# Attention order: the value product in two halves of 256 queries

### What does this kernel compute?

```python
q = (x @ Wq).reshape(b, s, 2 * H, hd)          # H = 16, hd = 4, s = 1024, b = 2
k = (x @ Wk).reshape(b, s, 2 * H, hd)
v = (x @ Wv).reshape(b, s, H, 2 * hd)
q = rope(q).transpose(0, 2, 1, 3) * scaling
k = rope(k).transpose(0, 2, 1, 3)
v = v.transpose(0, 2, 1, 3)
scores = jnp.einsum('bhqd,bhkd->bhqk', q, k)
probs = jax.nn.softmax(scores, axis=-1)
probs = probs.reshape(b, H, 2, s, s)
w = probs[:, :, 0] - lam * probs[:, :, 1]
attn = jnp.einsum('bhqk,bhkd->bhqd', w, v)
```

### What does the change do?

Each value product of a step is cut in two halves of 256 queries. The first half stands behind the second score matmul of the next step, the second half behind the fourth; the first half of step 0 of a phase stands at the end of step 1. The shift of the next phase's queries and the turning of outputs now stand between the third and the fourth score product. The evacuation of PVp stands ahead of the first exponential of step 1 instead of ahead of its third.

```diff
 OUT_STEP = 3
+EVAC_AT = (1, 0)
...
-            sp.wait_ge(pv_step, 2 * KT * (g - GB + 1))
+            sp.wait_ge(pv_step, 4 * KT * (g - GB + 1))
...
-        def outputs(p, k):
+        def outputs(p, k, half):
             g = p // 2
             pe.wait_ge(st_taken, ST_AT["exp", p, k, ORDER[k % 2][3]] + 1)
             if k == 0 and p:
                 pe.wait_ge(pv_evac, p)
+            q = slice(C // 2 * half, C // 2 * (half + 1))
             for aa in range(4):
                 v0 = (NB * NH * k + 2 * g + aa // 2) * VD
-                ins = pe.matmul(PV[RH * aa:RH * (aa + 1), :], Vw[:, v0:v0 + RH],
-                                E[(KT * p + k) % NE][:, aa, :], start=(k == 0), stop=(k == KT - 1))
+                ins = pe.matmul(PV[RH * aa:RH * (aa + 1), q], Vw[:, v0:v0 + RH],
+                                E[(KT * p + k) % NE][:, aa, q], start=(k == 0 and half == 0), stop=(k == KT - 1),
+                                skip_group_check=True)
             ins.then_inc(pv_step, 1)
...
-            if p and k == OUT_STEP:
-                turn_outputs(p - 1)
             maps = ORDER[k % 2]
             scores(p, k, maps[0])
...
             scores(p, k, maps[1])
             if more:
                 max_scores(n, 1)
-            if k == KT - 1 and p + 1 < PHASES:
-                shifted_queries(p + 1)
+            if s and k != 1:
+                outputs(*divmod(s - 1, KT), 0)
             scores(p, k, maps[2])
             if more:
                 max_scores(n + 1, 0)
+            if k == KT - 1 and p + 1 < PHASES:
+                shifted_queries(p + 1)
+            if p and k == OUT_STEP:
+                turn_outputs(p - 1)
             scores(p, k, maps[3])
             if more:
                 max_scores(n + 1, 1)
+            if k == 1:
+                outputs(p, 0, 0)
             if s:
-                outputs(*divmod(s - 1, KT))
+                outputs(*divmod(s - 1, KT), 1)
...
-            act.wait_ge(pv_step, KT * (p + 1))
+            act.wait_ge(pv_step, 2 * KT * (p + 1))
...
-                act.wait_ge(pv_step, s - NE + 1)
+                act.wait_ge(pv_step, 2 * (s - NE + 1))
...
                 for m, aa in enumerate(ORDER[k % 2]):
-                    if k == KT - 1 and m == 2 and p + 1 < PHASES:
+                    if k == KT - 1 and m == 3 and p + 1 < PHASES:
                         take_shifted(p + 1)
-                    if p and k == 1 and m == 2:
+                    if p and k == OUT_STEP and m == 3:
+                        take_outputs(p - 1)
+                    if p and (k, m) == EVAC_AT:
                         evacuate(p - 1)
                     exponentials(p, k, aa)
```

More of the change, by code:

```diff
@@ L65, in st_order @@
         for k in range(KT):
-            if p and k == OUT_STEP:
-                yield "out", p - 1, 0, 0
             for m, aa in enumerate(ORDER[k % 2]):
-                if k == KT - 1 and m == 2 and p + 1 < PHASES:
+                if k == KT - 1 and m == 3 and p + 1 < PHASES:
                     yield "shift", p + 1, 0, 0
+                if p and k == OUT_STEP and m == 3:
+                    yield "out", p - 1, 0, 0
                 yield "exp", p, k, aa
@@ L773, in _ @@
                 max_scores(n + 1, 1)
+            if k == 1:
+                outputs(p, 0, 0)
             if s:
-                outputs(*divmod(s - 1, KT))
+                outputs(*divmod(s - 1, KT), 1)
             if (p, k) == VEC_AT:
                 turn_vectors()
-        outputs(PHASES - 1, KT - 1)
+        for half in range(2):
+            outputs(PHASES - 1, KT - 1, half)
         turn_outputs(PHASES - 1)
@@ L1125, in _ @@
             for k in range(KT):
-                if p and k == OUT_STEP:
-                    take_outputs(p - 1)
                 for m, aa in enumerate(ORDER[k % 2]):
-                    if k == KT - 1 and m == 2 and p + 1 < PHASES:
+                    if k == KT - 1 and m == 3 and p + 1 < PHASES:
                         take_shifted(p + 1)
-                    if p and k == 1 and m == 2:
+                    if p and k == OUT_STEP and m == 3:
+                        take_outputs(p - 1)
+                    if p and (k, m) == EVAC_AT:
                         evacuate(p - 1)
```

### What did one profiled run look like?

One profiled execution on the slowest core, in us unless ns is written; L12 is line 12 of the kernel. 1 busy time (PEld: TensorE's weight loads), 2 busy tenths in 40 slices (PEclk: granted clock), 3 DMA queues, 4 the chain that ended last, 5 costly groups with the idle time before them and its releaser, 6 DMA issues.

```text
span 1245.2 us, 18625 instructions
## 1 busy us (share of the span) xinstructions
PE 1002.0 (80%) x6184; PEld 412.0 (33%) x6185; DVE 924.2 (74%) x1420; ACT 764.6 (61%) x1563; POOL 210.7 (17%) x207
## 2 busy tenths in 40 slices
PE   5699989898889899898989885369999283868990
PEld 2222222222222222222222224346666262645660
DVE  6898989898888989898988876725555569363334
ACT  2278888888888888888888884224444451621333
POOL 8300000000000000000000000632222241063662
PEclk9689999999999999999999997559999695978995
DMA  4489920000000000000000004811111210011433
GB/s 150 157 196 215 162 39 14 14 1 13 14 6 8 13 14 1 13 14 14 1 13 1 1 1 149 249 37 35 38 34 31 70 36 1 1 33 40 121 87 102
DMA packets 76817, 66.59 MB, mean 53 GB/s; under 512 B 9386, under 2 KB 66111, under 8 KB 76743
## 3 DMA queue, kind: packets, MB, share of 16 engines
q1 hardware_dynamic: 70647, 53.91, 17.9%
q0 software_dynamic: 6096, 11.71, 3.2%
HBM read 34.93 MB, written 33.04 MB: 55 GB/s over the span
## 4 chain that ended last, share of the span: by engine, by line
PE 55%; ACT 17%; DVE 12%; issue 8%; POOL 3%; DMA 3%; SPq 1%; ACTq 0%; DVEq 0%; POOLq 0%
PE PVp L743 21%; ACT E L1121 14%; PE ST L733 14%; PE SM L864 6%; PE SM L1035 3%; POOL xslots L584 2%; DVE mx L1407 2%; PE ST L1045 2%; PE ST L718 2%; DVE XS L1488 1%; PE PVp L881 1%; ACT PVs L1100 1%; DVE stats L1473 1%; DVE U L1646 1%; PE SM L957 1%
## 5 line engine op out<-in xcount | busy, mean ns | idle before, releaser
L1407 DVE TENSOR_REDUCE mx<-SM 128x1 f32<-128x1024 f32 x512 | 602.6, 1219 | 73.5 <-PE SM L691 61.3
L1121 ACT ACTIVATE E<-ST 128x512 f32<-128x512 f32 x1024 | 537.2, 604 | 98.3 <-PE ST L733 95.2
L733 PE MATMUL ST<-Q,KG 64*128 64x512 bf16 x1024 | 314.1, 383 | 51.1 <-ACT E L1121 33.3
L691 PE MATMUL SM<-KG,QG 64*128 64x512 bf16 x1024 | 341.9, 392 | 5.6 <-DVE mx L1407 4.0
L743 PE MATMUL PVp<-E,Vw 128*32 128x512 f32 x2048 | 272.9, 604 | 20.7 <-ACT PVs L1100 20.6
L584 POOL DMA_INDIRECT xslots<-XI,idx x64 | 63.5, 992 | 801.5 <-DVE idx L1560 781.7
L733 PEld LDWEIGHTS ST<-Q,KG 64*128 64x128 bf16 x1024 | 76.1, 94 | 359.7 <-ACT E L1121 324.3
L691 PEld LDWEIGHTS SM<-KG,QG 64*128 64x128 bf16 x1024 | 75.2, 94 | 66.0 <-DVE mx L1407 58.6
L1642 DVE TENSOR_TENSOR A<-SM,B 128x512 f32<-128x512 f32 x39 | 27.0, 691 | 69.2 <-PE SM L864 69.2
L1227 ACT ACTIVATE A<-A 128x512 f32<-128x512 f32 x39 | 24.6, 631 | 78.0 <-DVE A L1642 78.0
L743 PEld LDWEIGHTS PVp<-E,Vw 128*32 128x32 f32 x2048 | 41.3, 108 | 80.8 <-issue 50.5
(11 more groups left out here) (311 smaller groups left out, 1097.6 us busy)
## 6 DMA issues: line engine op xcount, KB each, us to landing
xslots<-XS SPq DMA_DIRECT2D x4, 2064.0 KB, 34.3
xslots<-XS SPq DMA_DIRECT2D x1, 3096.0 KB, 14.0
QG<-qrows SPq DMA_DIRECT2D x64, 48.0 KB
KG<-krows SPq DMA_DIRECT2D x64, 48.0 KB
XE<-xslots SPq DMA_DIRECT2D x39, 64.5 KB, 1.8
VF<-xslots SPq DMA_DIRECT2D x16, 129.0 KB, 2.6
orows<-XS POOLq DMA_DIRECT2D x4, 512.0 KB, 8.7
W1A<-in_W1a SPq DMA_DIRECT2D x8, 256.0 KB, 6.9
```

The costliest lines, as they stand in the source:

```text
L691: ins = pe.matmul(SM[n % 2][:, C * h:C * (h + 1)], QG[g % GB][r, P * qt:P * (qt + 1)], KG[g % GB][r, aa % 2, C * h:C * (h + 1)], start=Tru ...
L733: pe.matmul(bank[:], KG[g % GB][r, aa % 2, P * k:P * (k + 1)], Q2[p % 2][r, :], start=True, stop=True).then_inc(st_ready, 1)
L1121: act.activation(E[s % NE][:, aa, :], ST[n % 3][:], ACT.Exp).then_inc(st_taken, 1)
L1407: dve.reduce_max(mx[p % 2][:, m // 4, aa:aa + 1], SM[n % 2][:], AX).then_inc(sm_taken, 1)
```

### How long did it take before?

| what | value |
|---|---|
| time, median of 3 runs | 1253.38 us |
| the profiled execution: time, span | 1247.02 us, 1245.2 us |
| busy in the span: TensorE, VectorE, ScalarE | 80%, 74%, 61% |
| one phase, 483.52 to 504.97 us: length | 21.45 us |
| busy in that phase: TensorE, VectorE, ScalarE | 19.28, 19.14, 17.78 us |
| granted TensorE clock in that phase | 1.00 of full speed |
| chain that ended last: PVp L743, E L1121, ST L733 | 21%, 14%, 14% of the span |

### What did the forecast say?

The prediction took VectorE, fed by TensorE, to bound the attention: 1.4 of 1.83 us of waits per phase would come back, over 31 phases 43 us, so 1253.4 - 43 = 1210 us, range 1194 to 1236 us.

### Faster or slower?

The kernel now needs 3.5% less time.

The changed kernel takes 1209.28 us (median of 4 runs, 1206.63 to 1212.15) against 1253.11 us for the kernel before (4 runs, 1252.34 to 1254.19). The ratio is 0.9654, 95% interval 0.964 to 0.9667.

What follows compares the result with a forecast made beforehand.

Steps and rivals of the forecast that it cites:

- The sum, 1.4 us back per phase, 43 us, 1210 us: Whole kernel: of 1.83 us of waits per phase 1.4 us come back, over 31 phases 43 us, so 1253.4 - 43 = 1210 us.
- VectorE bounds the plain step with 2.42 us: Plain step: VectorE needs 7.27 / 3 = 2.42 us, the chain of waits is no shorter, and the change takes nothing off VectorE.
- Of 1.83 us of waits a quarter stays: VectorE's three waits per phase, 1.83 of 21.45 us: a quarter stays where shift and turn still delay a unit.
- a remark that they might close up: VectorE's maxima: a little less than 1196 us, the time if all waits went, if the reductions also close up.
- The block broken in two gives the loop slack, at 0.1 to 0.2 us of TensorE per step: Value product: 1.00 us becomes two of about 0.5 us, giving slack; a second start costs TensorE 0.1 to 0.2 us per step.
- The evacuation no longer holds up a value product: Step 1 of a phase: it has no value product until its end, so the evacuation delays none; no separate size given.
- Shift and turn: Their places in a phase: they still delay a unit, keeping a quarter of the 1.83 us of waits.
- The rival, short matmuls at 0.8 us per half, 1285 us: Value product halves: fixed cost makes each about 0.8 us, TensorE needs 0.25 us more per step than VectorE; slower, chance 0.09.

### Why was the prediction right in its sum and wrong in its account?

The main cause of the measured 1253.1 to 1209.3 us is that the value product no longer stands as one block of 1.00 us in the loop between TensorE and ScalarE, so a plain step takes 2.22 us instead of 2.45. With the two halves placed apart and nothing else changed, the kernel took 1214.7 us and a phase 20.26 us instead of 21.45. With the halves directly one after the other it took 1254.0 us, as before.

Once the halves are in place the parts add up, in us per phase of 21.45:

| part of the change | us per phase | from which pairs |
|---|---|---|
| value product in halves, placed apart | -1.19 | 21.45 to 20.26 |
| evacuation ahead of the first exponential | -0.44 | 20.26 to 19.82, 20.38 to 19.95 |
| shift and turn between 3rd and 4th score product | +0.12 to +0.13 | 20.26 to 20.38, 19.82 to 19.95 |
| sum | -1.50 | 21.45 to 19.95 |

Without the halves the two moves together brought 0.40 us (21.05), and with them 1.19 - 1.50 = -0.31 us, so the worth of a part hangs a little on the others. Nor do the shorter plain steps come through whole: eight times 2.45 - 2.22 us would be 1.84 us, and with the halves alone 1.19 arrive, as shift, turn and evacuation then cost 2.50 us per phase instead of 1.85. Why they cost more beside shorter steps was not tested.

Point by point:

- *The sum, 1.4 us back per phase, 43 us, 1210 us.* Measured 1.50 us per phase and 43.8 us in all, 1253.1 to 1209.3 us. Over 31 phases 1.50 us would be 46.5 us; one phase gave back 4.8 of them. That the sum fits so well is luck, as the next two points show.
- *VectorE bounds the plain step with 2.42 us.* This step failed. The loop of exponential, score product and value product took 2.45 us and set the pace of the units; two maxima took 2.35 us, and VectorE then waited 0.10 us for the next unit. With units ready sooner the maxima start 1.13 us apart, 2.26 us per step, and a plain step fell to 2.22 us with nothing taken off VectorE. The 2.42 us came from a merged row of six maxima, 7.27 / 3, whose small waits the row does not print; a pace set by another engine was taken for a limit.
- *Of 1.83 us of waits a quarter stays.* Wrong too: 1.09 us stays. And 1.83 us was not all: with the four short waits the phase holds 2.24 us of idle time before maxima, as the page's 73.5 us, 2.3 us for each of 32 phases, could have told. The closer spacing of the maxima gave the other half of the gain, 0.76 us, which the prediction had only as a remark that they might close up. Two errors of opposite sign, each about 0.7 us per phase, made a sum that fits.
- *The block broken in two gives the loop slack, at 0.1 to 0.2 us of TensorE per step.* The mechanism holds, the price was somewhat low: two halves of 0.57 instead of 1.00 us are 0.14 us, and a second score product behind a value product adds 0.32 - 0.21 = 0.11, together about 0.25 us per step by the chain's lines.
- *The evacuation no longer holds up a value product.* Right, and worth 0.43 us per phase: with it put back alone the phase took 20.38 us instead of 19.95 and the kernel 1219.5 us. Step 1 is still the slow one: there the chain runs through the copy and the exponential behind it, as the lines of the changed kernel's chain show:

```profile
494.88 1.29 ACT E L1129 x3
496.16 0.26 issue
496.42 0.59 ACT E L1129
497.01 0.04 ACT PVs L1108
497.05 0.32 issue
497.36 0.64 ACT E L1129
...
498.43 1.00 PE PVp L745 x16
```

- *Shift and turn.* The prediction let them keep some of the waits, but gave their move no price. With both in their old places the kernel took 1200.9 us and the phase 19.82 us, so moving them cost 0.13 us per phase, about 4 us: each splits a pair of score products that otherwise follow each other in 0.32 + 0.21 us.
- *The rival, short matmuls at 0.8 us per half, 1285 us.* It fell: a half takes 0.57 us, and two together, as in the last line above, 1.00 us.
- *What no step had:* in the profiled execution of the changed kernel, max scores reach group 3, the fourth group of four maps, at 165.3 us, before its keys are there (168.5 us). They stood behind four stores of 2064 KB in the same queue; with these loads issued first the kernel took 1205.5 us and had no such wait. Faster phases alone don't make the keys late: with shift and turn back the phases are shorter still, and no such wait shows.

What bounds the plain steps now is TensorE, as the chain there goes from one TensorE piece to the next, 2.22 us per step; VectorE's 2.26 us for two maxima stand just as near. In step 1 the chain still goes through ScalarE for 3.3 us, from 494.79 to 498.05 us. TensorE's busy time, 19.74 of 19.95 us, doesn't show that part.

### What carries over to other kernels?

An engine that shows no idle time may still be paced by another: a merged row of a timeline hides short waits, so look at single instructions, compare the distance of their starts with a stretch where the inputs are surely ready, and follow the chain of waits through one plain step before calling the engine the bound. In a loop of two engines, break the longest block of the one and put work between the parts that the other is waiting for; splitting alone brings nothing. After a gain, look for the one period that got longer, and for loads that were issued in time only because the kernel was slow; and measure each part of a change, as one of them may cost what another brings.

### What did the runs show of the hardware?

- Four column groups of value matmuls, f32, took 1.00 us for 512 queries, 0.57 us for 256, and two directly joined halves 1.00 us again. The fixed part, 2 x 0.57 - 1.00 = 0.14 us, is paid per block and not per matmul. The weight loads of a half, eight of 0.11 us each, show as 0.16 us together in the timeline. The Trainium skill, "TensorE: Matmul & The Clock Gate", section "Part 2: What happens when you issue a matmul", says that weight loads are pulled ahead of matmuls in flight; the trace agrees, as the eight loads are over long before the 0.64 us of their matmuls are.
- Of two score products in a row the second takes 0.21 us in the chain, but one behind a different kind of matmul (a value product or a turn) takes 0.32 us.
- Maxima of 1.22 us each start 1.13 us apart when the next unit is ready, so they overlap by 0.09 us.
- Behind the wait of 3.2 us for the keys, TensorE ran at its lower clock for a time: the granted clock of the stretch from 160 to 180 us is 0.91 where it is 1.00 on either side, and in it that from 170 to 172 us is 0.50 (1.2 GHz), and score products in the chain took 0.42 to 0.54 us instead of 0.21 to 0.32. So the wait of 3.2 us cost 4.8 us.
- Whether the keys are late hangs on how long the stores and the loads behind them take to issue: the first load of keys was issued at 160.4 us in the changed kernel, and at 153.3 to 153.8 us in three others. With the evacuation late, with the halves alone, and with shift and turn back, the same order of issue showed no such wait in the one profile of each. Why the stores took longer in the changed kernel's profile stays open.
